# Loads ahead of the second stage, a new order of its steps, and PSUM accumulators dealt out anew in the first

**Profile.** The page is one execution under the profiler, slowest core; times in us unless marked ns, Lnnn a source line. Parts: engine busy times, 40 slices in busy tenths (PEclk is TensorE's granted clock), DMA queues, the critical chain, the costliest instruction groups (busy, mean ns, idle before and its releaser), DMA issues. The chain is left out here.

```text
span 953.9 us, 14123 instructions
## 1 busy us (share of the span) xinstructions
PE 709.7 (74%) x4773; PEld 537.3 (56%) x4773; DVE 550.5 (58%) x1829; ACT 338.5 (35%) x591; POOL 188.5 (20%) x184
## 2 busy tenths in 40 slices
PE   5679998899998999989367787887731299999300
PEld 4556666666676666755145576665621278888200
DVE  5477667666566666652367667666659922222265
ACT  4115444433434334447324122221145423333113
POOL 2001200011012333320101010100102332231384
PEclk9799999989998989989777899898965589999755
DMA  7876868456686556551722130201044355555476
GB/s 224 166 155 122 229 169 210 114 154 177 169 206 125 119 110 124 107 84 47 230 78 67 56 99 1 85 5 44 1 155 154 104 161 168 163 166 144 131 229 212
DMA packets 65480, 125.58 MB, mean 132 GB/s; under 512 B 14531, under 2 KB 29635, under 8 KB 62339
## 3 DMA queue, kind: packets, MB, share of 16 engines
q1 hardware_dynamic: 52819, 105.54, 40.5%
q0 software_dynamic: 10288, 18.75, 8.4%
q10 hardware_dynamic: 2304, 0.40, 0.3%
HBM read 75.93 MB, written 48.23 MB: 130 GB/s over the span
## 5 line engine op out<-in xcount | busy, mean ns | idle before, releaser
L473 DVE CUSTOM_DVE_ANT_0 masked<-ps_s,mask 128x256 bf16<-128x256 f32 (+1 forms) x512 | 173.5, 385 | 121.7 <-PE ps_s L584 121.2
L409 ACT ACTIVATE probs<-ps_e 128x512 f32<-128x512 f32 (+1 forms) x256 | 125.3, 543 | 139.9 <-PE ps_e L610 128.2
L584 PE MATMUL ps_s<-k_st,q_st 96*128 96x256 bf16 (+1 forms) x512 | 91.9, 277 | 24.2 <-DVE n_max L473 15.3
L603 PE MATMUL ps_e<-q_st,k_st 99*128 99x256 bf16 (+1 forms) x512 | 95.0, 268 | 5.1 <-DMA q_st<-m_part 4.7
L1299 DVE TENSOR_TENSOR l_lo<-ps_x,l_hi 128x512 fp32r<-128x512 f32 x39 | 27.0, 692 | 98.3 <-ACT l_hi L1200 98.3
L349 POOL DMA_INDIRECT s_dram<-e_value,e_index x32 | 50.6, 1582 | 117.0 <-DMA s_dram<-e_value,e_index 106.7
L603 PEld LDWEIGHTS ps_e<-q_st,k_st 99*128 99x128 bf16 x512 | 48.5, 101 | 33.9 <-issue 8.5
L584 PEld LDWEIGHTS ps_s<-k_st,q_st 96*128 96x128 bf16 x512 | 34.0, 102 | 54.2 <-DVE n_max L473 23.8
L646 PE MATMUL ps_o<-probs,v_sb 128*17 128x256 f32 (+1 forms) x1024 | 56.8, 364 | 0.7 <-ACT probs L409 0.7
L1165 POOL DMA_INDIRECT xg<-x_dram,pair_token x39 | 38.9, 997 | 90.1 <-PE ps_x L1351 75.8
L1188 ACT ACTIVATE s_raw<-ps_x 128x512 f32<-128x512 f32 x39 | 23.3, 597 | 84.1 <-PE ps_x L1366 84.1
(11 more groups left out here) (229 smaller groups left out, 1479.7 us busy)
## 6 DMA issues: line engine op xcount, KB each, us to landing
parts_dram<-parts SPq DMA_DIRECT2D x32, 384.0 KB, 2.6
y_dram<-s_raw SPq DMA_DIRECT2D x39, 256.0 KB, 2.0
s_dram<-x_raw SPq DMA_DIRECT2D x16, 512.0 KB, 3.8
o_dram<-o_sb SPq DMA_DIRECT2D x32, 256.0 KB, 4.1
s_raw<-s_dram SPq DMA_DIRECT2D x16, 512.0 KB, 4.1
k_st<-parts_dram SPq DMA_DIRECT2D x16, 384.0 KB, 6.4
q_st<-parts_dram SPq DMA_DIRECT2D x16, 384.0 KB, 7.9
x_raw<-in_x_t SPq DMA_DIRECT2D x4, 1024.0 KB, 11.7
```

The costliest lines, as they stand in the source:

```text
L409: act.activation(probs[:, head % SLOTS, c0:c1], ps_e[e % 3][:, 0:c1 - c0], ACT.Exp).then_inc(exp_done, 1)
L473: last = dve.tensor_tensor_reduce(out=masked[:, s % 2, n * width:(n + 1) * width], in0=ps_s[s % 2][:, n * width:(n + 1) * width], in1=mask ...
L584: mm = pe.matmul(ps[:, n * width:(n + 1) * width], q_st[0:ROWS, r % STACKS, h, i * P:(i + 1) * P], k_st[0:ROWS, r % STACKS, h, (i + 1) * P ...
L603: mm = pe.matmul(ps_e[e % 3][:, c0:c0 + width], k_st[0:MROWS, r % STACKS, h, j * P:(j + 1) * P], q_st[0:MROWS, r % STACKS, h, j * P:j * P ...
```

**Starting point.**

| what | value |
|---|---|
| time, median of 3 runs | 951.8 us (948.45 to 954.38) |
| the profiled execution's own time | 955.63 us |
| its span | 953.9 us |
| PE busy | 709.7 us (74%) |
| DVE busy | 550.5 us (58%) |
| ACT busy | 338.5 us (35%) |
| POOL busy | 188.5 us (20%) |
| last matmul of `attention` begins | 454.07 us |
| first matmul of `cross` begins | 469.45 us |
| first transfer of `experts` in the chain that ended last | 703.10 us |

**Task.**

```
x = layernorm(x + window_attention(x))      # 32 heads of 16, window 128, output times Wo
q, k = ctx @ Wq.T + bq, ctx @ Wk.T + bk     # ctx: 4 x 512 x 256
x = layernorm(x + x_transposed_mix(x, softmax(q @ k.T)))   # x_m[l,m] = sum_n x[l,n] A[m,n], per batch
logits = x @ gate.T                          # top 2 of 8 experts
x = layernorm(x + x @ W.T + sparse expert contribution)
```

**Patch.**

`attention` gets steps that issue `cross`'s first loads (weights, context, Wo, the outputs of batches 0 and 1, x of batch 0) from plan time 104 of 128 on, and a copy of the spread identity `id_r` on GpSimd; the tiles for them lie in one arena that `attention`'s x and weight tiles, `cross` and `experts` share. Only the denominators, x of batch 1 and the gate are loaded at the start of `cross`. In `cross`'s plan `o_t` of the next batch comes ahead of `mix`, and the first `o_proj` behind `energies(1)`. `ps_s` gets three banks and `ps_e` two.

```diff
+    at += [(104.0 + 2 * n, "ahead", n) for n in range(6)] + [(119.0, "ahead_id", 0)]
...
-        x_raw = sb("x_raw", [P, KC, T], F32)
+        x_raw = arena.at("x_raw", [P, KC, T], F32, 0)
...
-        ps_s = [ctx.enter_context(nc.psum_tensor(f"ps_s{i}", [P, T], F32)) for i in range(2)]
-        ps_e = [ctx.enter_context(nc.psum_tensor(f"ps_e{i}", [P, T], F32)) for i in range(3)]
+        ps_s = [ctx.enter_context(nc.psum_tensor(f"ps_s{i}", [P, T], F32)) for i in range(3)]
+        ps_e = [ctx.enter_context(nc.psum_tensor(f"ps_e{i}", [P, T], F32)) for i in range(2)]
...
+            def load_ahead(n):
+                if n == 0:
+                    wait_full(sp, ("proj_v", ROUNDS - 2, TILES - 1))
+                    wait_full(sp, ("proj_k", ROUNDS - 1, 2))
+                    for i in range(2):
+                        sp.wait_ge(filled[i], 16 * PIECES * KC // 2)
+                    sp.dma_start(ahead.wx_raw[:, 0], late["wxq_t"].rearrange("(k p) n -> p k n", p=P)).then_inc(ahead.wx_in, 16)
...
+                if n == 1:
+                    sp.dma_start(ahead.c_raw[:], late["ctx_t"][0].rearrange("(k p) t -> p k t", p=P)).then_inc(ahead.c_in, 16)
+                if n == 2:
+                    sp.dma_start(ahead.wo_raw[:], late["wo_t"].rearrange("(k p) n -> p k n", p=P)).then_inc(ahead.wo_in, 16)
+                if n == 3:
+                    load_outputs(sp, ahead, o_dram, 0)
+                if n == 4:
+                    sp.dma_start(ahead.x_sb[0][:], late["x"][0].rearrange("(i p) f -> p i f", p=P)).then_inc(ahead.x_in[0], 16)
+                if n == 5:
+                    load_outputs(sp, ahead, o_dram, 1)
...
+                if kind == "ahead_id":
...
+                    pool.tensor_copy(ahead.id_r[:], c.id_f[:].rearrange("p (g h) -> p g h", g=B * KC).unsqueeze(2)
+                                     .broadcast_to([P, B * KC, DK, HEADS // KC])).then_inc(ahead.id_done, 1)
...
-                    if s >= 2:
-                        pe.wait_ge(s_max_done, s - 1)
-                    ps, per = ps_s[s % 2], 4 if i == 0 else 2
+                    if s >= 3:
+                        pe.wait_ge(s_max_done, s - 2)
+                    ps, per = ps_s[s % 3], 4 if i == 0 else 2
...
-                        if e >= 3:
-                            pe.wait_ge(exp_done, e - 2)
+                        if e >= 2:
+                            pe.wait_ge(exp_done, e - 1)
...
-    plan = energies(0) + turned("o_t", 0) + rows("o_proj", 0) + turned("a_t", 0) + energies(1)
+    plan = energies(0) + turned("o_t", 0) + turned("a_t", 0) + energies(1) + rows("o_proj", 0)
     for b in range(B):
-        plan += turned("x1_t", b) + rows("mix", b)
+        plan += turned("x1_t", b)
+        plan += turned("o_t", b + 1) if b + 1 < B else []
+        plan += rows("mix", b)
         if b == B - 1:
             plan += last_part(b - 1)
         else:
-            plan += turned("a_t", b + 1) + turned("o_t", b + 1) + rows("o_proj", b + 1)
+            plan += turned("a_t", b + 1) + rows("o_proj", b + 1)
...
-            act.activation(id_r[:], c.id_f[:].rearrange("p (g h) -> p g h", g=B * KC).unsqueeze(2)
-                           .broadcast_to([P, B * KC, DK, HEADS // KC]), ACT.Copy).then_inc(w_hi_done, 1)
```

More of the change, by code:

```diff
@@ L9 @@
+import math
 from contextlib import ExitStack
@@ L55, with __init__, at @@
 MROWS = ROWS + 3
+KB = 1024
+class Arena:
+    def __init__(self, nc, ctx):
+        self.nc, self.base = nc, nc.sbuf_base
+        ctx.enter_context(nc.sbuf_tensor("arena", [P, 72 * KB // 4], F32))
+    def at(self, name, shape, dt, offset):
+        return self.nc.alloc_sbuf_tensor_at(name, shape, dt, offset=self.base + offset)
+class Ahead:
+    def __init__(self, nc, ctx, arena):
+        sem = lambda name: ctx.enter_context(nc.semaphore(name))
+        self.c_raw = arena.at("c_raw", [P, CC, T], F32, 0)
+        self.wx_raw = arena.at("wx_raw", [P, 2, CC, DX], F32, 4 * KB)
+        self.on_sb = [arena.at(f"on_sb{i}", [P, KC, T], F32, (8 + 8 * i) * KB) for i in range(2)]
+        self.x_sb = [arena.at(f"x_sb{i}", [P, TILES, D], F32, (24 + 8 * i) * KB) for i in range(2)]
+        self.wo_raw = arena.at("wo_raw", [P, KC, D], F32, 40 * KB)
+        self.id_r = arena.at("id_r", [P, B * KC, DK, HEADS // KC], F32R, 64 * KB)
+        self.bias = ctx.enter_context(nc.sbuf_tensor("bias_x", [P, 2], F32))
+        self.wx_in, self.c_in, self.wo_in, self.id_done = sem("wx_in"), sem("c_in"), sem("wo_in"), sem("id_done")
+        self.x_in = [sem(f"x_in{i}") for i in range(2)]
+        self.on_in = [sem(f"on_in{i}") for i in range(2)]
 class Common:
@@ L77, in __init__, with load_outputs @@
         self.top, self.top_i = sb("top", [P, TT, 8], F32), sb("top_i", [P, TT, 8], mybir.dt.uint32)
+def load_outputs(sp, ahead, o_dram, b):
+    for k in range(KC):
+        heads = o_dram[b, k * HEADS // KC:(k + 1) * HEADS // KC]
+        sp.dma_start(ahead.on_sb[b % 2][:, k], heads[:, 0:DK].rearrange("h d t -> d h t")).then_inc(ahead.on_in[b % 2], 16)
 def attention_plan():
@@ L124, in later, with attention @@
     return [step for *_, step in sorted(out)]
-def attention(nc, c, x_t, wq_t, wk_t, wv_t, parts_dram, o_dram, idx_row, idx_col, atoms, eaw, imp_t, w_t, s_dram):
+def attention(nc, c, arena, ahead, late, x_t, wq_t, wk_t, wv_t, parts_dram, o_dram, idx_row, idx_col, atoms, eaw, imp_t, w_t, s_dram):
     plan, times = attention_plan()
@@ L144, in attention @@
         sem = lambda name: ctx.enter_context(nc.semaphore(name))
-        x_raw = sb("x_raw", [P, KC, T], F32)
[L147 to L150, removed]
+        x_raw = arena.at("x_raw", [P, KC, T], F32, 0)
+        x_hi = arena.at("x_hi", [P, KC, T], F32R, 8 * KB)
+        x_lo = arena.at("x_lo", [P, KC, T], F32R, 16 * KB)
+        w_hi = arena.at("w_hi", [P, 3, KC, D], F32R, 24 * KB)
+        w_lo = arena.at("w_lo", [P, 3, KC, D], F32R, 48 * KB)
         q_st = sb("q_st", [P, STACKS, HR, T], BF16)
@@ L241, in load_stacks @@
                                  .broadcast_to([DK, repeat, HR, T])).then_inc(q_stacked[r % STACKS], 16)
+            def load_ahead(n):
[5 more added lines that the diff above has]
+                    sp.dma_start(ahead.wx_raw[:, 0], late["wxq_t"].rearrange("(k p) n -> p k n", p=P)).then_inc(ahead.wx_in, 16)
+                    sp.dma_start(ahead.wx_raw[:, 1], late["wxk_t"].rearrange("(k p) n -> p k n", p=P)).then_inc(ahead.wx_in, 16)
+                    sp.dma_start(ahead.bias[:, 0:1], late["bxq"]).then_inc(ahead.wx_in, 16)
+                    sp.dma_start(ahead.bias[:, 1:2], late["bxk"]).then_inc(ahead.wx_in, 16)
+                if n == 1:
[8 more added lines that the diff above has]
+                    load_outputs(sp, ahead, o_dram, 1)
             def load_piece(n):
@@ L285, in _ @@
                     load_stacks(r)
+                if kind == "ahead":
+                    if r == 3:
+                        for i in range(2):
+                            sp.wait_ge(o_stored[i], 16 * GROUPS * PER_BATCH * 2 // 2)
+                    load_ahead(r)
                 if kind == "fill":
@@ L362, in _ @@
                     pool.tensor_copy(spread[:, r % 2], w_piece[:, r % 2].unsqueeze(2).broadcast_to([P, ROWS_S, E])).then_inc(spread_done, 1)
+                if kind == "ahead_id":
+                    wait_full(pool, ("proj_v", ROUNDS - 2, TILES - 1))
+                    wait_full(pool, ("proj_k", ROUNDS - 1, 2))
+                    pool.tensor_copy(ahead.id_r[:], c.id_f[:].rearrange("p (g h) -> p g h", g=B * KC).unsqueeze(2)
+                                     .broadcast_to([P, B * KC, DK, HEADS // KC])).then_inc(ahead.id_done, 1)
                 if kind == "split_x" and r == 0:
@@ L408, in _ @@
                         act.wait_ge(e_full, e + 1)
-                        act.activation(probs[:, head % SLOTS, c0:c1], ps_e[e % 3][:, 0:c1 - c0], ACT.Exp).then_inc(exp_done, 1)
+                        act.activation(probs[:, head % SLOTS, c0:c1], ps_e[e % 2][:, 0:c1 - c0], ACT.Exp).then_inc(exp_done, 1)
                 if kind == "max_in":
@@ L473, in _ @@
                         last = dve.tensor_tensor_reduce(
-                            out=masked[:, s % 2, n * width:(n + 1) * width], in0=ps_s[s % 2][:, n * width:(n + 1) * width],
+                            out=masked[:, s % 2, n * width:(n + 1) * width], in0=ps_s[s % 3][:, n * width:(n + 1) * width],
                             in1=mask[:].rearrange("p w k -> p (w k)")[:, 2 * P - width:], scale=-1.0, scalar=-NEG,
@@ L598, in _ @@
                         e = 2 * (HR * r + h) + half
-                        if e >= 3:
-                            pe.wait_ge(exp_done, e - 2)
+                        if e >= 2:
+                            pe.wait_ge(exp_done, e - 1)
                         for j in (2 * half, 2 * half + 1):
                             c0, width = 2 * P * (j % 2), min(2 * P, T - j * P)
```

(86 more changed lines are left out.)

**Effect.** Faster: a run takes 4.7% less time than it did.

| | before | after |
|---|---|---|
| time, median | 950.36 us (4 runs) | 906.18 us (4 runs, 900.42 to 913.28) |
| ratio, with 95% interval | | 0.9533 [0.9452, 0.9615] |
| the profiled execution's own time | 955.63 us | 908.95 us |
| its span | 953.9 us | 907.2 us |
| PE busy | 709.7 us (74%) | 701.4 us (77%) |

What follows compares the result with a forecast made beforehand. TensorE, taking its steps in plan order, was to set the pace in the first two stages, its idle time being what counts. Gains of 26 + 6 + 3 + 6 + 10 - 4 = 47 us gave 905 us, range 890 to 922.

Steps and rivals of the forecast that it cites:

- Divisions ahead of the mixes: Cross stage, three later batches: 8.8 us less per projection (wait and slow start), 26 us in all; mixes' waits 6 us.
- The first projection moved back: Cross stage: 8.8 us wait filled with map's transposes and next energies, normalisation left open; net gain 3 us.
- Loads ahead: Start of cross: matmuls could start near 461, but denominators hold the next step; 6 us gained, perhaps 1 lost in attention.
- Accumulators: Attention: a third accumulator for maxima gains some 10 us; two for exponentials cost some 3 us, mostly in last rounds.
- The way to slower: Attention: two exponential accumulators stall TensorE 0.54 us in each of 128 heads, 69 us; about 980 us, slower 0.02.

Runs made afterwards that it cites:

- the second trace of the changed kernel: The changed kernel with nothing altered, timed again beside the kernel before in more rounds: 907.11 us, ratio 0.9520.

**Why the prediction was right, and which terms were mis-sized.**

The main cause of the gain is the new order of the cross stage's steps, and in it the placing of the next batch's division ahead of the mix. With the order alone the kernel took 914.8 us against 954.2, a ratio of 0.9579 [0.9537, 0.9620]; with the old order back in the changed kernel it took 940.5. In the traces the cross stage, from its first matmul to the expert stage's first transfer, lasts 233.1 to 233.7 us in the two kernels with old order and late loads, 232.2 with old order and early loads, and 197.5 to 199.8 in the five traces with the divisions ahead of the mixes, late loads or early, with or without the first projection's move. The forecast was 905 us; the measured medians are 906.2 and 907.1.

**Divisions ahead of the mixes: forecast 26 us for three projections and 6 for three mixes; shown, 26.4 and 9.2 us.** Each later projection had waited 6.83 us for the divided outputs and then run its first twelve matmuls in 4.78 to 4.89 us, at a granted clock of 0.56 where it was read; now it follows the transposes at once, and the twelve take 2.87 to 2.88 us, at 1.00. The Trainium skill says of this, in "TensorE: Matmul & The Clock Gate", Part 1: The HAM clock gate, that the slow state is the default and that activity releases it; these rows agree. The mixes' waits shrank by the 6 us that were forecast (2.35, 2.67 and 2.69 us before; none, 0.82 and 0.81 after). What the 6 us left out is the slow clock behind two of them. The second mix's first and thirteenth matmul, before and after:

```profile
576.59 1.86 PE L1041 MATMUL ps_c<-a_hi,t_hi 128*128 128x512 f32 x4 [2.67 <-issue]
...
581.02 1.08 PE L1041 MATMUL ps_c<-a_hi,t_hi 128*128 128x512 f32 x4
```

```profile
552.21 1.20 PE L1090 MATMUL ps_c<-a_hi,t_hi 128*128 128x512 f32 x4 [0.82 <-DVE t_lo L990]
...
555.08 1.09 PE L1090 MATMUL ps_c<-a_hi,t_hi 128*128 128x512 f32 x4
```

The first twelve took 4.43 us before, at a granted clock of 0.61, and 2.87 after, at 1.00; in the third mix it was 4.40 and 2.89. From the first mix to the last the trace before has 152.8 us (523.77 to 676.57), the trace after 117.7 (509.96 to 627.63). These 35.1 us are not quite the same sum: the first mix's wait lies outside, and some 2 us of them are the second batch's division, which has moved ahead of the first mix.

**The first projection moved back: forecast 3 us net; none shown in the time.** This is the step that failed. The forecast had the 8.8 us wait filled with the map's transposes and the next energies, and only the normalisation left open behind the projection. The normalisation came out, as a wait of 5.2 us, but the 8.8 us were filled only in part: TensorE waited 4.4 us for the map itself, and 6.3 us with the new order alone. With the first projection alone put back, the stretch from the first energy matmul to the first mix took 46.10 us, against 44.80 and 43.84 in the two traces of the changed kernel, so in the traces the move gains 1.3 to 2.3 us there. (Before the change the stretch took 47.09 us, without the second batch's division, which is 2.4 us of matmuls, and with the first mix's wait of 2.35.) But the last logits, some 140 us after the first mix, then ran eight of their twelve matmuls at a clock of 0.51, and 5.39 us lay between their start and that of the transposes behind them, where it had been 3.81. In the four traces with the projection in its old place the expert stage's first transfer comes 26.3 to 26.5 us after the last mix began; in the four with it in the new place, 28.2 to 28.4. With the first projection alone put back the kernel took 904.0 us, a ratio of 0.9482 [0.9450, 0.9513] beside 0.9520 [0.9486, 0.9554] for the change.

**Loads ahead: forecast 6 us, because the denominators, still loaded at the start of cross, would hold the next step; the trace gained 8.3 us.** The denominators kept ScalarE from splitting the first product until 462.47, but that cost nothing: TensorE, at two matmuls in 1.05 us, finished the second product only at 463.59, and the energies need both. From attention's last product to cross's first matmul it takes 6.6 us in every kernel with early loads, and 13.9 to 15.4 in those with late ones. Of the two things that had held that matmul, the loads and ScalarE's copy, the loads counted. The copy ended at 460.88 us in the kernel before, and ScalarE then still waited for transfers:

```profile
464.41 0.63 ACT L824 ACTIVATE wx_hi<-wx_raw 128x512 fp32r<-128x512 f32 x1 [3.53 <-DMA bias_x<-in_bxk]
...
468.25 1.06 ACT L830 ACTIVATE c_hi<-c_raw 128x1024 fp32r<-128x1024 f32 x1 [3.22 <-DMA c_raw<-in_ctx_t]
```

The loads cost attention nothing that shows, where 1 us was forecast: with the old accumulators and early loads its last product began at 454.48 us, before at 454.07. The loads were not timed alone; with the accumulators, in the old order, they made 0.9882.

**Accumulators: forecast 10 us less for the maxima and 3 more for the exponentials; the waits changed by 11.8 less and 5.0 more.** A third term was not in the sum: TensorE waited 3.6 us more for the transfer of the maxima (4.7 to 8.3). It is 4.0 to 5.9 us in the three traces with the old accumulators and 8.3 to 11.4 in the five with the new. By themselves the accumulators gave 945.8 us, 0.9923 [0.9896, 0.9951], close to the forecast 7 us. The way to slower, a 0.54 us stall in each head, did not happen: there were 16 waits of at most 0.5 us, and in the changed kernel's trace nine of them lie after 430 us, when the last scores had been reduced to maxima (429.8 us). What stays open is their worth inside the changed kernel: with the old accumulators put back it took 0.9508 [0.9480, 0.9536] of the time before, with the new ones 0.9520 [0.9486, 0.9554], while in the traces of the changed kernel attention's last product begins 4 to 6 us sooner with the new ones than in the trace with the old put back. Runs of the changed kernel spread over 900 to 913 us, more than the term.

So the total came out within some 2 us in part by luck, as terms erred both ways in the two traces: 3.6 us more in the projections and mixes, 2.3 more at the start of cross, 2.8 less at the first projection with the end of the stage, and 2.8 less in attention (0.4 less by the second trace of the changed kernel) than accumulators and loads were to give there together.

**What to carry to other kernels.**

Where one engine takes steps strictly in order, look for a producer step whose consumer follows it at once, and move the producer ahead of some long step that needs neither: here that was worth more than early loads and buffers together. Price each removed TensorE wait as the wait plus the slow matmuls behind it, from the rows on either side of it. A gain of about 2 us from moving a step was lost again here at the end of the stage, so judge such a move by the stage's end and not by the gap that was closed.

**What was not expected of the hardware.**

The clock behind an equal wait differed. Ahead of the last transposes TensorE stood 4.77 us both before and after the change; the transposes then took 3.55 and 3.65 us. Before, the logits behind them began at 1.17 us for four matmuls; after, the first eight took 3.5 us in all at a granted clock of 0.51 and the next four 1.08. Of the eight traces, two of the changed kernel and one of each other, the four with the first projection in its new place have the slow logits (2.05 us for their first four matmuls, against 1.17 in the other four) and an end of the stage that is 1.7 to 2.1 us longer. Why that should decide it these runs do not show.
